# Attention scores of four heads: one block-diagonal matmul, or four matmuls on 32 array rows each

## The diff under test

`k_diag` becomes `k_heads`, 128 partitions of 80 columns (77 keys and 3 of padding), with no zeros between heads. Each score matmul of 128 x 308 becomes four, one for each head, with 32 partitions of contraction and 80 columns; head `j` reads partitions 32j to 32j+31 of both operands and writes bank `j`, where the four token tiles stand at columns 0, 80, 160 and 240. The stationary operand of each is 32 x 128 of `qT`. The keys are loaded by one transfer for a sequence in place of four. The mask addition reads the four banks in the new order. A spacer tile keeps the memory addresses that the feed-forward stage counts on.

```diff
+KPAD = 80
...
-            nc.gpsimd.memset(k_diag[:, :, :, :].bitcast(F32), 0.0)
+            nc.gpsimd.memset(k_heads[:, :, :, KEYS:].bitcast(F32), 0.0)
...
-        score = ctx.enter_context(nc.psum_tensor("score", [P, TT, 512], F32))
+        score = ctx.enter_context(nc.psum_tensor("score", [P, HG, 512], F32))
...
-                    for j in range(HG):
-                        rows = slice(j * DK, (j + 1) * DK)
-                        sp.dma_start(
-                            k_diag[rows, par, :, j * KEYS:(j + 1) * KEYS].bitcast(F32),
-                            one(k_dram, b)[:, rows, :, :, :].rearrange("o p t g k -> (o p) (t g) k").bitcast(F32),
-                        ).then_inc(k_in[par], 16)
+                    sp.dma_start(
+                        k_heads[:, par, :, 0:KEYS].bitcast(F32),
+                        one(k_dram, b).rearrange("o p t g k -> (o p) (t g) k").bitcast(F32),
+                    ).then_inc(k_in[par], 16)
...
-                        score[:, :, 0:GK].rearrange("p t (h k) -> p t h k", k=KEYS),
+                        score[:, :, 0:TT * KPAD].rearrange("p h (t k) -> p t h k", k=KPAD)[:, :, :, 0:KEYS],
...
                     for t in range(TT):
                         for i, (s, m) in enumerate(PASSES):
-                            mm = nc.tensor.matmul(score[:, t, 0:GK], qT[:, g % 2, s, t * P:(t + 1) * P],
-                                                  k_diag[:, par, m * KT + g, :], start=(i == 0), stop=(i == 2))
+                            for j in range(HG):
+                                rows = slice(j * DK, (j + 1) * DK)
+                                mm = nc.tensor.matmul(score[:, j, t * KPAD:(t + 1) * KPAD],
+                                                      qT[rows, g % 2, s, t * P:(t + 1) * P],
+                                                      k_heads[rows, par, m * KT + g, :], start=(i == 0), stop=(i == 2))
                     mm.then_inc(score_full, 1)
...
-            k_diag = ctx.enter_context(nc.sbuf_tensor("k_diag", [P, 2, 2 * KT, GK], F32R))
+            ctx.enter_context(nc.sbuf_tensor("ffn_room", [P, 2, 2 * KT, GK - KPAD], F32R))
+            k_heads = ctx.enter_context(nc.sbuf_tensor("k_heads", [P, 2, 2 * KT, KPAD], F32R))
```

More of the change, by code:

```diff
@@ L188, in attention_head, with keys_and_values @@
                          (on_sync, on_vector, on_gpsimd, on_scalar))
-def keys_and_values(nc, head, ctxT, wT, b_k, b_v, k_dram, v_dram, w_q, w_o, k_diag, v_diag):
+def keys_and_values(nc, head, ctxT, wT, b_k, b_v, k_dram, v_dram, w_q, w_o, k_heads, v_diag):
     ROWS = [(r, min(P, CTX - r)) for r in range(0, CTX, P)]
@@ L433, in bank_of, with attention @@
     return ORDER[(what, b if isinstance(b, int) else BATCH // 2)] % 2
-def attention(nc, head, ff_head, x, mask, k_dram, v_dram, x2_dram, w_q, w_o, k_diag, v_diag):
+def attention(nc, head, ff_head, x, mask, k_dram, v_dram, x2_dram, w_q, w_o, k_heads, v_diag):
     with ExitStack() as ctx:
@@ L887, in scores @@
                     if g == 0:
-                        pe.wait_ge(k_in[par], by_parity(b, par) * (8 * HG) + 16 * HG)
+                        pe.wait_ge(k_in[par], by_parity(b, par) * 8 + 16)
                     wait(pe, masked, b * KT + g)
@@ L1594, in xattn_ffn @@
             head = attention_head(nc, ctx, x_sb, x, ident, b_q, b_o)
-            keys_and_values(nc, head, ctxT, (wkT, wvT, wqT, woT), b_k, b_v, k_dram, v_dram, w_q, w_o, k_diag, v_diag)
-            attention(nc, head, ff_head, x, mask, k_dram, v_dram, x2_dram, w_q, w_o, k_diag, v_diag)
+            keys_and_values(nc, head, ctxT, (wkT, wvT, wqT, woT), b_k, b_v, k_dram, v_dram, w_q, w_o, k_heads, v_diag)
+            attention(nc, head, ff_head, x, mask, k_dram, v_dram, x2_dram, w_q, w_o, k_heads, v_diag)
         feed_forward(nc, ff_head, out)
```

## What the kernel has to compute

```python
def _L0_xattn_ref(query, key_in, value, mask, w_q, b_q, w_k, b_k, w_v, b_v, w_out, b_out):
    q = _split_heads(query @ w_q.T + b_q)      # (16, 16 heads, 512, 32)
    k = _split_heads(key_in @ w_k.T + b_k)     # (16, 16 heads, 77, 32)
    v = _split_heads(value @ w_v.T + b_v)
    scores = jnp.einsum('bhqd,bhkd->bhqk', q, k) / jnp.sqrt(jnp.float32(D_K))
    scores = jnp.where(mask == 0, jnp.float32(-1000000000.0), scores)
    attn = jax.nn.softmax(scores, axis=-1)
    out = jnp.einsum('bhqk,bhkd->bhqd', attn, v)
    out = out.transpose(0, 2, 1, 3).reshape(query.shape[0], -1, D_MODEL)
    return out @ w_out.T + b_out
...
x = x + _L0_xattn_ref(_layernorm(x, axis=-1), ctx_1024, ctx_1024, mask, w_q, ...)
x = x + _L0_ffn_ref(_layernorm(x, axis=-1), ...)
```

## The kernel as it stood

| | before |
|---|---|
| time, median of 3 | 2179.84 us |
| profiled execution, span | 2179.5 us |
| TensorE matmuls busy | 2059.2 us (94%), 9656 |
| TensorE weight loads busy | 1676.2 us (77%), 9656 |
| VectorE busy | 1549.2 us (71%) |
| ScalarE busy | 1224.8 us (56%) |
| GpSimd busy | 815.2 us (37%) |
| score matmuls (line 892) | 768, 126.1 us busy, 314 ns mean |
| loads of `k_diag` | 64 of 77 KB, 3.5 us each to landing |

### One profiled run, no edit

How to read it: one execution, slowest core, us unless ns; L and a number is a source line. 1 busy time by engine, 2 the same in 40 slices (tenths; PEclk the granted TensorE clock), 3 DMA queues, 4 the chain that set the end, 5 groups by cost and what they waited for, 6 DMA issues and landing times.

```text
span 2179.5 us, 31709 instructions
## 1 busy us (share of the span) xinstructions
PE 2059.2 (94%) x9656; PEld 1676.2 (77%) x9656; DVE 1549.2 (71%) x2294; ACT 1224.8 (56%) x2567; POOL 815.2 (37%) x633
## 2 busy tenths in 40 slices
PE   6779999999999999788999999999999999999999
PEld 6567887888888887566777777777777777777777
DVE  3478888888888886795676667667666666666665
ACT  3266666676666664453555554564555455455453
POOL 1023332333333333453434434443443443444342
PEclk9889999999999999898999999999999999999999
DMA  9712333222332213421011001101101100110100
GB/s 215 167 39 59 102 95 85 77 76 73 100 93 80 83 50 128 150 88 40 1 39 39 6 34 39 39 0 39 39 0 39 39 15 24 39 39 0 39 20 20
DMA packets 148023, 127.87 MB, mean 59 GB/s; under 512 B 88720, under 2 KB 99216, under 8 KB 147936
## 3 DMA queue, kind: packets, MB, share of 16 engines
q1 hardware_dynamic: 147936, 126.89, 19.8%
HBM read 83.21 MB, written 43.65 MB: 58 GB/s over the span
## 4 chain that ended last, share of the span: by engine, by line
PE 36%; issue 9%; POOL 7%; DVE 5%; ACT 1%; DVEq 0%; POOLq 0%; ACTq 0%
PE acc L1533 22%; PE g_bank L1515 7%; PE g_bank L1519 7%; POOL a L1302 3%; DVE y L1430 3%; POOL hT L1295 2%; POOL x L1288 2%; ACT y L1364 1%; PE g_bank L1493 1%; DVE x L1447 1%; DVE w_f L1090 1%; POOL rstds L1110 0%; DVE y L1436 0%; DVE lo_peak L1101 0%; DVE stats L1068 0%
## 5 line engine op out<-in xcount | busy, mean ns | idle before, releaser
L1430 DVE SCALAR_TENSOR_TENSOR y<-g_bank,s_col,y 128x512 f32<-128x512 f32 x768 | 573.9, 747 | 415.3 <-ACT y L1364 381.6
L1533 PE MATMUL acc<-w,a 128*128 128x512 f32 x3072 | 762.2, 397 | 0.2 <-POOL a L1302 0.2
L1533 PEld LDWEIGHTS acc<-w,a 128*128 128x128 f32 x3072 | 576.2, 189 | 138.3 <-POOL a L1302 2.6
L1302 POOL TENSOR_TENSOR a<-y,a 128x512 fp32r<-128x512 f32 x256 | 331.5, 1295 | 613.4 <-ACT a L1377 612.7
L1515 PE MATMUL g_bank<-hT,w 128*128 128x512 f32 x1024 | 415.2, 405 | 31.2 <-DVE y L1430 15.5
L1519 PE MATMUL g_bank<-hT,w 128*128 128x512 f32 x1024 | 404.0, 394 | 0.0
L1364 ACT ACTIVATE y<-g_bank,b_col,s_col 128x512 f32<-128x512 f32 x256 | 199.1, 778 | 322.4 <-PE g_bank L1519 206.1
L1377 ACT ACTIVATE a<-y 128x512 fp32r<-128x512 f32 x256 | 162.2, 634 | 261.7 <-DVE y L1436 261.7
L583 POOL TENSOR_TENSOR prob<-prob,inv 128x1232 f32<-128x1232 f32 x64 | 144.1, 2251 | 432.4 <-DVE inv L765 432.4
L645 ACT ACTIVATE prob<-prob,neg_peak 128x77 f32<-128x77 f32 x1024 | 274.9, 356 | 2.2 <-DVE neg_peak L757 2.2
L1515 PEld LDWEIGHTS g_bank<-hT,w 128*128 128x128 f32 x1024 | 193.6, 189 | 93.8 <-DVE y L1430 26.2
(11 more groups left out here) (90 smaller groups left out, 2210.9 us busy)
## 6 DMA issues: line engine op xcount, KB each, us to landing
x_sb<-in_x SPq DMA_DIRECT2D x16, 1024.0 KB, 6.0
res<-in_x SPq DMA_DIRECT2D x64, 256.0 KB, 3.1
x_kept_dram<-res SPq DMA_DIRECT2D x64, 256.0 KB, 2.0
x<-x_kept_dram SPq DMA_DIRECT2D x16, 1024.0 KB, 5.3
out_x<-x SPq DMA_DIRECT2D x64, 256.0 KB, 2.0
w_codes<-in_fc_q SPq DMA_DIRECT2D x32, 256.0 KB, 3.0
k_kept_dram<-k_out SPq DMA_DIRECT2D x32, 154.0 KB, 6.1
k_diag<-k_kept_dram SPq DMA_DIRECT2D x64, 77.0 KB, 3.5
```

The lines of the kernel that those rows point to most:

```text
L1302: nc.gpsimd.tensor_tensor(a[:, f % 2, LO, :], y[:, f % 2, :], a[:, f % 2, HI, :].bitcast(F32), ALU.subtract).then_inc(a_lo, 1)
L1430: nc.vector.scalar_tensor_tensor(out=y[:, f % 2, :], in0=g_bank[k][:, :], scalar=s1_col[:, k, f:f + 1], in1=y[:, f % 2, :], op0=ALU.mult, ...
L1533: mm = nc.tensor.matmul(acc[:, t, :], a[:, f % 2, s, t * P:(t + 1) * P], w[f][:, W2 + m, :], start=(f == 0 and i == 0), stop=(f == NF - 1 ...
```

## Timing with the edit

Change in run time: +0.57%.

The changed kernel takes 2193.34 us, the median of four (2191.44 to 2195.21), against 2179.89 us (2178.87 to 2183.01) for the kernel before: a ratio of 1.0057, 95% interval 1.0043 to 1.0072. It is 13.4 us slower.

What follows compares the result with a forecast made beforehand. The prediction took TensorE to bound the attention stage. Its likeliest case, key-side quartets at 240 ns against 148 ns over 768 score matmuls, added 71 us to the kernel before, giving 2,250 us, range 2,140 to 2,375 us.

Steps and rivals of the forecast that it cites:

- TensorE bounds the stage: Attention stage: TensorE, busy 241.54 of 250 us, is the limit, so nearly every nanosecond of score time changes the stage.
- A quartet costs 240 ns, so +71 us: Score matmuls, likeliest case: streams overlap, loads follow one another at about 60 ns each; 768 x (240 - 148) = +71 us.
- the right side: Whole kernel: forecast slower by over 0.2%, chance 0.65; faster by over 0.2% had 0.30.
- The strongest way to the other side: Score matmuls: four row groups' loads and streams all overlap, some 90 ns a quartet, 45 us off, about 2,145 us.
- The side paths: Key loads, zero fill and softmax bank order: fewer larger loads, smaller fill and another order lie off the path.

## Afterwards

### Why the prediction was right on the side and wrong on the size

**The main cause of the slowdown is TensorE's clock, which the prediction did not have.** The change turned twelve dense score matmuls of 308 columns into 48 small ones of 80 columns on 32 rows. Behind one such block in each sequence TensorE waits for VectorE. Before, the clock stayed at 2.4 GHz through that wait of 1.06 us, all 12 times that it came in the steady stretch of 13 sequences. After the change it fell to 1.2 GHz for 3.4 us behind 8 of 12. A sequence with a fall took 48.2 us, one without 46.7, and each took 46.9 before. So 8 x 1.3 = 10.4 us were lost and 5 x 0.2 = 1 us won in 13 steady sequences, which agrees with the 9.6 us by which that stretch grew. That stretch holds 9.6 of the 10.5 us by which the profiled execution grew; the kernel as a whole grew by 13.4 us, from 2179.89 to 2193.34.

**That it is the light work and not the longer wait alone** was shown by two runs. With full-height matmuls of 232 and 308 columns ahead and the wait lengthened to 1.28 us the clock never fell in the steady part, and the kernel took 1.0003 of the time before (0.9993 to 1.0013). With twelve more small matmuls in the changed kernel and the wait cut to 0.96 us it fell behind 9 of 12 (1.0078 of the time before). A wait that is harmless behind dense work is not harmless behind light work. Two more runs agree without separating the two. With four dense matmuls added ahead of the small ones, which also cut the wait to 0.37 us, the clock never fell in the steady part, and 0.32% came back (1.0025 against 1.0057) although TensorE did more; the steady stretch came out 2.7 us shorter than before the change, so there the falls are what the change cost. With full-height matmuls of which eight had only 78 columns and a wait of 1.36 us, it fell behind 6 of 12 (1.0034), so that small matmuls are not needed for it. What picks the waits that bring a fall among those of one trace, alike in length, stays open.

**TensorE bounds the stage, so that its savings and losses pass through.** The prediction took this for nearly every nanosecond. It held for two of the four score blocks of a sequence. Where no wait is near, with eight of a block's twelve dense matmuls narrowed, a block cut by 0.24 us shortened the sequence by 0.23 us, and one cut by 0.32 us by 0.30 us. But group 0's block stands ahead of the long wait, where a saving only lengthened it (1.06 to 1.29 us), and behind group 1's a wait of 0.36 us appeared: from the transposes ahead of that block to the queries behind it both kernels took 3.27 us.

**A quartet costs 240 ns, so +71 us.** This term was wrong, and it is the step that failed. A quartet is the four small matmuls, one for each head, that replace one dense matmul; the prediction took their weight loads of 128 columns to follow one another, at about 60 ns each. The quartets follow one another at 112 ns with loads and all, less than the 148 ns of the dense matmul. With 112 ns the prediction's own sum gives 768 x (112 - 148) = -28 us, a faster kernel. That the kernel came out slower, as forecast, has the other cause above, so the right side was luck. The strongest way to the other side, with 90 ns a quartet, had the better price. At full height a matmul of 78 columns with a load of its own took about 110 ns (an estimate from a block of twelve, eight of them narrowed, that took 1.46 us), so four matmuls of 32 rows go through in the time of one at full height. That they stand on different rows is not shown to be the reason: with the loops exchanged, so that neighbours in the program stood on the same rows, the block took 1.49 us in place of 1.47, with starts 10 ns apart. The Trainium skill, "TensorE: Matmul & The Clock Gate", Part 3, says that matmuls on different row groups overlap, with their weight loads, and start about 4 ns apart; this case's trace agrees, with starts 3 to 4 ns apart. The same page's section on LDWEIGHTS says that a load of 32 rows takes as long as one of 128, since the columns count; the trace agrees in that from 450 to 700 us the loads of 32 x 128 last 186 ns on average and those of 128 x 128 for the output projection 188, but four such loads did not follow one another.

**The gain of a quartet, 0.3 us a block and some 20 us in all, did not arrive either.** Of the 0.31 us that a block gained (1.78 to 1.47 us), 0.16 us went ahead of the first small matmul, where the full-height transposes end, and 0.05 us in the transposes behind it: 0.10 us was left. The loss behind is not one of leaving the 32 rows, since it was there too behind full-height matmuls of 78 columns. Whether the 0.16 us is owed to the 32 rows or to the 80 columns was not tried. With two of four blocks counting, that is 0.2 us a sequence (46.9 to 46.7), or 3 us for 13 sequences had the clock held. The cheap quartet and the dear clock were two errors in opposite directions, the larger of which was the first: the quartet was priced 768 x (240 - 112) = 98 us too high, and the clock, some 10 us, was not priced at all.

**The side paths.** Fewer key transfers, the smaller zero fill and the bank order of the softmax did lie off the path: the mask addition took 1434 ns before and after, and the first score block began 2.1 us later although GpSimd's zero fill had shrunk from 4.2 to 0.1 us.

What stays open: which property of the small matmuls makes them light, their 32 rows or their 80 columns. The falls with eight matmuls of 78 columns at full height suggest that few columns can be enough, but the wait there was also 0.08 us longer than where there was no fall. Whether rows count besides was not tried.

### What to carry to other kernels

Packing small matmuls into row groups can be as cheap as it promises and still lose, if it stands next to a wait: read the granted clock of the stretch after the change, and look at untouched instructions that have grown (here 409 to 428 ns). A wait of 1 us on a TensorE that is 97% busy may be harmless only because of the dense work around it, so before thinning that work out, find the waits beside it, or put the thin work where nobody waits. And measure a thinned block together with its neighbours: of the 0.31 us that the block of 48 small matmuls gained, 0.21 us were lost in the transposes on its two sides.

### What the runs showed of the hardware

- Four matmuls of 32 rows, 80 columns and a 32 x 128 load each go through TensorE every 112 ns (fp32r, 2.4 GHz), whether the program lists them row group after row group or three in a row on the same rows.
- From the first of eight full-height transposes to the block behind them it took 0.96 us with such a block and 0.80 with the dense one. The four transposes behind took 0.40 us in place of 0.35, and so they did behind full-height matmuls of 78 columns.
- At full height, a block of twelve matmuls took 1.78 us to the next start with 308 columns in all twelve, 1.54 with 232 columns in eight of them and 1.46 with 78 in the eight: of 76 columns cut, 0.24 us came back, and of 154 more only 0.08.
- The clock fell behind 9 of 12 waits of 0.96 us and 8 of 12 of 1.29 us with light work ahead (60 and 48 matmuls of 32 rows and 80 columns), and stayed at 2.4 GHz behind 12 of 1.28 us with twelve full-height matmuls of 232 and 308 columns ahead. In the changed kernel's steady part each fall lasted 3.4 us.
